# Delta stage of a hybrid block: the convolution moved behind the projections, rows normalised one iteration ahead, beta moved into the inverse

## What was changed

- The rows of group i+4 (not i+3) are normalised in iteration i, by a new `stage_v`: statistics on VectorE at slot 18 (before: 7), power on GpSimd at 20, normalisation on ScalarE at 29. Group 0 keeps slots 7, 8 and 9 of iteration -3.
- Transposes of the normalised rows go from slots 19 and 20 to 9 and 11, the two convolutions from 30 and 34 (21 and 40 for groups 1 and 2) to 13 and 16, their silu from 33 and 34 (21 and 40) to 14 and 17, for all groups. The slots of routing are as before: transposes of its rows on TensorE at 17, logits at 18, the choice on VectorE at 18.
- R is gone. Values go unscaled by ScalarE from PSUM into a tile `vk`, in a copy of their own beside that of keys and queries; normalised keys are written into the same tile, so TensorE takes both together. Beta instead stands on the diagonal of the inverse: it is transposed (128x32) and copied onto the diagonal (128x32). The factor -beta of the grams becomes one of two per head and half of the columns, the first -1 in part of the rows (`upper_half`).

```diff
-        kn = sb1("kn", [3, BPB, KW])
-        R = sb1("R", [2, BPB, HEADS, RH])
+        vk = sb1("vk", [3, CG, 3, 2, HEADS, DK])
...
-        nbeta = sb1("nbeta", [BPB, HEADS])
+        beta_p = sb1("beta_p", [C])
+        nbeta = sb1("nbeta", [BPB, HEADS, 2])
+        upper_half = sb1("upper_half", [2])
...
+        t_diag = bass.AP(tensor=t_p[:, :, :].tensor, offset=t_p[:, :, :].offset,
+                         ap=[list(t_p[:, :, :].ap[0]), [C + 1, C]])
...
-        L_VAR = 7
-        L_RSTD = 8
-        L_Y = 9
-        L_T = 19
-        L_CONV = ((30, 34), (21, 40))
-        L_H = ((33, 34), (21, 40))
+        L_VAR = (7, 18)
+        L_RSTD = (8, 20)
+        L_Y = (9, 29)
+        L_TAPS = 10
+        L_SETUP = 18
+        L_T = (9, 11)
+        L_CONV = (13, 16)
+        L_H = (14, 17)
...
-        def ramp(g):
-            return int(1 <= g <= 2)
+        def ahead(i, t, at):
+            return 0 if i == -3 and t == at[0] else i + 4 if 1 <= i + 4 < B and t == at[1] else None
...
-            def stage_l(g, t):
-                if t == L_RSTD:
+            def stage_v(i, t):
+                g = ahead(i, t, L_RSTD)
+                if g is not None:
                     pool.wait_ge(s("d_var"), g + 1)
                     power(rstd, shift).then_inc(s("d_rstd"), 1)
...
-                if t == L_VAR:
+            def stage_v(i, t):
+                g = ahead(i, t, L_VAR)
+                if g is not None:
                     ve.wait_ge(s(f"x_in{[k for k, (g0, g1) in enumerate(LOADS) if g0 <= g < g1][0]}"), 16 * B)
                     variances(g * BPB, BPB, "d_var", "d_y", g * BPB)
...
-                for k, (dst, c0, h0) in enumerate(((kn[:, g % 3], 0, 0), (qn[:, :, :], KW, HEADS))):
+                keys = vk[:, g % 3, :, 2]
+                queries = qn[:, :, :].rearrange("p (c n) (h d) -> p c n h d", c=CG, d=DK)
+                for k, (dst, c0, h0) in enumerate(((keys, 0, 0), (queries, KW, HEADS))):
                     if t == A_KN + k:
                         ve.wait_ge(s("d_rn"), g + 1)
-                        ve.tensor_tensor(dst.rearrange("p n (h d) -> p n h d", d=DK),
-                                         kqv[:, :, c0:c0 + KW].rearrange("p n (h d) -> p n h d", d=DK),
-                                         bc(rn[:, :, h0:h0 + HEADS], 3, DK), ALU.mult).then_inc(s("d_kn"), 1)
+                        ve.tensor_tensor(dst,
+                                         kqv[:, :, c0:c0 + KW].rearrange("p (c n) (h d) -> p c n h d", c=CG, d=DK),
+                                         bc(rn[:, :, h0:h0 + HEADS].rearrange("p (c n) h -> p c n h", c=CG), 4, DK), ALU.mult).then_inc(s("d_kn"), 1)
                 if t == A_RV:
-                    ve.tensor_scalar(beta[:, :, :], th[:, :, :], 0.5, 0.5, ALU.mult, ALU.add)
-                    marks["beta"] = ch.mark(ve.tensor_scalar(nbeta[:, :, :], th[:, :, :], -0.5, -0.5, ALU.mult, ALU.add))
-                for half in range(GPB):
-                    hb = slice(half * GB, (half + 1) * GB)
-                    if t == A_RV + half:
-                        ch.wait(marks["beta"])
-                        if g >= 2:
-                            ve.wait_ge(s("d_uwp"), (g - 1) * CG)
-                        ve.tensor_tensor(R[:, g % 2, hb, :, 0:DV],
-                                         kqv[:, hb, V0:V0 + HEADS * DV].rearrange("p n (h d) -> p n h d", d=DV),
-                                         bc(beta[:, hb, :], 3, DV), ALU.mult)
-                if t == A_RK:
-                    ve.wait_ge(s("d_kn"), 2 * g + 1)
-                    ve.tensor_tensor(R[:, g % 2, :, :, DV:RH], kn[:, g % 3].rearrange("p n (h d) -> p n h d", d=DK),
-                                     bc(beta[:, :, :], 3, DK), ALU.mult).then_inc(s("d_R"), 1)
+                    marks["beta"] = ch.mark(ve.tensor_scalar(beta[:, :, :], th[:, :, :], 0.5, 0.5, ALU.mult, ALU.add))
+                    ve.tensor_scalar(nbeta[:, :, :, 0], th[:, :, :], upper_half[:, 0:1], upper_half[:, 1:2], ALU.mult, ALU.add)
+                    ve.tensor_scalar(nbeta[:, :, :, 1], th[:, :, :], -0.5, -0.5, ALU.mult, ALU.add)\
+                        .then_inc(s("d_beta"), 1)
+                if t == A_RV + 1:
+                    ch.wait(marks["beta"])
+                    marks["beta_p"] = ch.mark(ve.transpose(beta_p[:, :], beta[:, :, :].rearrange("p n h -> p (n h)")))
                 if t in A_GRAM:
                     c = A_GRAM.index(t)
                     ve.wait_ge(s("d_gram"), g * CG + c + 1)
                     both = slice(2 * c, 2 * c + 2)
                     grams = ps[:, 0:4, 0:P].rearrange("p b (h z t) -> p b h z t", h=2, z=2)
-                    ve.tensor_tensor(n_c[:, both].rearrange("p n (a h) t -> p (n a) h t", h=2), grams[:, :, :, 0],
-                                     bc(nbeta[:, both].rearrange("p n (a h) -> p (n a) h", h=2), 3, C), ALU.mult)
+                    if c == 0:
+                        ve.wait_ge(s("d_beta"), g + 1)
+                    ve.tensor_tensor(n_c[:, both].rearrange("p n (a h) (z t) -> p (n a) h z t", h=2, z=2),
+                                     grams[:, :, :, 0].rearrange("p b h (z t) -> p b h z t", z=2),
+                                     bc(nbeta[:, both].rearrange("p n (a h) z -> p (n a) h z", h=2), 4, SUB), ALU.mult)
                     ve.tensor_tensor(gp[:, g % 3, both].rearrange("p n (a h) t -> p (n a) h t", h=2), grams[:, :, :, 1],
                                      bc(bc(m_p[:, :], 1, 2), 1, 4), ALU.mult).then_inc(s("d_gp"), 1)
...
                 i = t - B_INV + 1
                 if t == 0 and step == 0:
+                    ch.wait(marks["beta_p"])
+                    marks["ones"] = ch.mark(ve.tensor_copy(t_diag, beta_p[:, :]))
                     ve.wait_ge(s("d_gp"), (g + 1) * CG)
                     ve.transpose(n_p[:, :, :].rearrange("p i l -> p l i"), n_c[:, :, :, :].rearrange("p n h j -> p j (n h)")).then_inc(s("d_np"), 1)
                 if 1 <= i < SUB and step == 0:
                     if i == 1:
+                        ch.wait(marks["ones"])
...
-                    if 0 <= i + 3 < B:
-                        stage_l(i + 3, t)
+                    stage_v(i, t)
...
-            def stage_l(g, t):
-                if t == L_Y:
+            def stage_v(i, t):
+                g = ahead(i, t, L_Y)
+                if g is not None:
                     act.wait_ge(s("d_rstd"), g + 1)
                     normalise(g * BPB, lambda j: y[:, j, :], rstd, shift, "d_y")
+            def stage_l(g, t):
                 for r in range(2):
-                    if t == L_T + r:
+                    if t == L_T[r]:
                         act.wait_ge(s("d_T"), g * GPB + r + 1)
                         tile = ps[:, BK_A, :].rearrange("p (c j t) -> p c j t", c=CG, j=Q)
                         if g + 1 < B:
...
                             act.wait_ge(s("d_conv"), (g - 2) * GPB + r + 1)
                         act.copy(yT[:, g % 2, r, :, 3:3 + P].rearrange("p j (c t) -> p c j t", t=C), tile)\
                             .then_inc(s("d_yT"), 1)
-                    if t == L_H[ramp(g)][r]:
+                    if t == L_H[r]:
...
-                        act.wait_ge(s("d_R"), g)
+                        act.wait_ge(s("d_kn"), 2 * g)
+                        act.wait_ge(s("d_beta"), g)
+                        if g >= 3:
+                            act.wait_ge(s("d_uwp"), (g - 2) * CG)
                         if g >= 4:
                             act.wait_ge(s("d_og"), (g - 3) * GPB)
                     bank = (BK_A, BK_B)[n % 2]
-                    act.copy(kqv[:, n, :], ps[:, bank, 0:G0])
+                    act.copy(kqv[:, n, :], ps[:, bank, 0:KQ])
+                    act.copy(vk[:, g % 3, n // 2, 0:2, n % 2], ps[:, bank, V0:G0].rearrange("p (h z d) -> p z h d", z=2, d=DK))
...
-                r = t - L_T
-                if 0 <= r < 2:
+                if t in L_T:
+                    r = L_T.index(t)
                     for c in range(CG):
                         n = 2 * c + r
                         pe.wait_ge(s("d_y"), g * BPB + n + 1)
...
                         ins = pe.transpose(ps[:, BK_A, c * P:(c + 1) * P], y[:, n, :], ident[:, :])
                     ins.then_inc(s("d_T"), 1)
                 for r in range(2):
-                    if t == L_CONV[ramp(g)][r]:
+                    if t == L_CONV[r]:
                         pe.wait_ge(s("taps"), 1)
                         pe.wait_ge(s("d_yT"), g * GPB + GPB)
-                        pe.wait_ge(s("d_kqTs"), 2 * (g - 1) if ramp(g) and r == 0 else 2 * g)
+                        if g >= 2:
+                            pe.wait_ge(s("d_kqTs"), 2 * (g - 1))
...
-                        src = (kn[:, g % 3], qn[:, :, :])[z]
                         pe.wait_ge(s("d_kn"), 2 * g + z + 1)
-                        pe.wait_ge(s("d_yT"), min(g + 2, B) * GPB)
+                        pe.wait_ge(s("d_h"), min(g + 2, B) * GPB)
...
```

(45 more changed lines are left out.)

## The program it belongs to

```python
# x: (8, 1024, 128); four stages, each x = x + stage(layernorm(x))
# delta stage: H = 4 heads, dk = 16, dv = 32
h = silu(sum(conv_w[:, i] * xp[:, i:i + L, :] for i in range(4)))   # causal convolution of the normalised rows
q, k, v = h @ Wq, h @ Wk, h @ Wv          # by head; q and k l2-normalised
beta = sigmoid(h @ Wb)
# by head and chunk, with a state S carried from chunk to chunk:
kb = kc * bc[:, None]
A = jnp.tril(kb @ kc.T, -1)
U = solve_triangular(eye + A, vc * bc[:, None] - kb @ S, lower=True)
o = qc @ S + jnp.tril(qc @ kc.T) @ U
S = S + kc.T @ U
# then rms norm of o, gate g * sigmoid(g) with g = h @ Wg, and @ Wo
# the stages behind: a mixture of experts (top 2 of 8), a linear recurrence, the experts again
```

## The kernel as it stood

| what | value |
|---|---|
| time, median of 3 (range) | 1366.52 us (1366.06 to 1366.82) |
| profiled execution: its time, its span | 1372.05 us, 1370.0 us |
| busy over the span: TensorE, VectorE, ScalarE, GpSimd | 74%, 78%, 53%, 58% |
| mean granted TensorE clock, share of full speed | 0.798 |
| 237.5 to 296.3 us (one iteration, 58.8 us): TensorE, VectorE, ScalarE busy | 44.83, 54.14, 27.33 us |
| 29.2 to 68.7 us (iteration -2, 39.5 us): TensorE, VectorE, ScalarE busy | 25.41, 13.84, 15.98 us |

### Profiler output for the unedited kernel

The page is one execution under the profiler, slowest core; times in us unless marked ns, Lnnn a source line. Parts: engine busy times, 40 slices in busy tenths (PEclk is TensorE's granted clock), DMA queues, the critical chain, the costliest instruction groups (busy, mean ns, idle before and its releaser), DMA issues.

```text
span 1370.0 us, 33072 instructions
## 1 busy us (share of the span) xinstructions
PE 1007.4 (74%) x11963; PEld 737.2 (54%) x11963; DVE 1070.2 (78%) x3207; ACT 719.3 (53%) x1541; POOL 793.7 (58%) x670
## 2 busy tenths in 40 slices
PE   4657768677786565799999964676664599999950
PEld 2224455555555454588888852343333388788840
DVE  2386798989989884689888845998888589788845
ACT  3344353553534221567777744656665477777730
POOL 3332257566655516457777651268888757777650
PEclk9677778696876656699999985766676699999985
DMA  5100101111110102369788833122111669788839
GB/s 133 53 23 26 49 25 61 36 50 45 64 60 30 59 3 98 131 220 307 253 278 289 274 103 114 34 81 70 39 39 46 221 217 297 251 271 289 285 109 348
DMA packets 78625, 184.33 MB, mean 135 GB/s; under 512 B 16735, under 2 KB 44826, under 8 KB 68224
## 3 DMA queue, kind: packets, MB, share of 16 engines
q1 hardware_dynamic: 51280, 142.04, 31.0%
q0 software_dynamic: 17280, 35.70, 7.4%
q10 hardware_dynamic: 9904, 4.49, 1.2%
HBM read 131.20 MB, written 52.79 MB: 134 GB/s over the span
## 4 chain that ended last, share of the span: by engine, by line
PE 30%; DVE 23%; POOL 21%; issue 14%; ACT 6%; DMA 4%; SPq 1%; POOLq 0%; DVEq 0%; ACTq 0%
POOL xs L653 11%; POOL res L703 6%; PE ps L1739 6%; PE ps L1959 2%; PE ps L1961 2%; PE ps L1960 2%; DMA res<-orow,idt 2%; PE ps L1971 2%; PE ps L1973 2%; PE ps L1972 2%; DVE prod L829 2%; PE ps L1777 2%; DVE t_p L833 1%; PE ps L1797 1%; ACT y L1401 1%
## 5 line engine op out<-in xcount | busy, mean ns | idle before, releaser
L703 POOL DMA_INDIRECT res<-orow,idt x284 | 295.3, 1040 | 124.2 <-issue 81.8
L653 POOL DMA_INDIRECT xs<-ysc,slot_u x256 | 281.4, 1099 | 114.4 <-issue 73.9
L1149 DVE TENSOR_TENSOR hidl<-hidf,hidh 128x512 fp32r<-128x512 f32 (+1 forms) x320 | 198.6, 636 | 19.7 <-ACT hidh L1593 14.0
L1591 ACT ACTIVATE hidf<-ps,wb 128x512 f32<-128x512 f32 (+1 forms) x320 | 198.5, 655 | 5.7 <-PE ps L1961 4.9
L1959 PE MATMUL ps<-yTh,wb 128*128 128x512 f32 (+1 forms) x320 | 126.5, 395 | 0.0
L1971 PE MATMUL ps<-hidh,wb 128*128 128x512 f32 (+1 forms) x320 | 124.6, 389 | 0.0
L1961 PE MATMUL ps<-yTh,wb 128*128 128x512 f32 (+1 forms) x320 | 119.2, 373 | 0.0
L1960 PE MATMUL ps<-yTl,wb 128*128 128x512 f32 (+1 forms) x320 | 119.1, 372 | 0.0
L1973 PE MATMUL ps<-hidh,wb 128*128 128x512 f32 (+1 forms) x320 | 117.8, 368 | 0.0
L1972 PE MATMUL ps<-hidl,wb 128*128 128x512 f32 (+1 forms) x320 | 117.4, 367 | 0.0
L1601 ACT ACTIVATE out_t<-ps,wb 128x512 f32<-128x512 f32 (+1 forms) x80 | 51.4, 642 | 113.9 <-PE ps L1973 113.9
(11 more groups left out here) (293 smaller groups left out, 2567.4 us busy)
## 6 DMA issues: line engine op xcount, KB each, us to landing
wb<-wblob SPq DMA_DIRECT2D x80, 1032.0 KB
xt<-xs SPq DMA_DIRECT2D x62, 288.0 KB
wblob<-hl SPq DMA_DIRECT2D x16, 512.0 KB
fin<-res SPq DMA_DIRECT2D x14, 512.0 KB, 10.6
hidf<-res SPq DMA_DIRECT2D x10, 512.0 KB, 4.2
res<-orow,idt POOLq DMA_INDIRECT x284
xs<-ysc,slot_u POOLq DMA_INDIRECT x256
rs<-res SPq DMA_DIRECT2D x8, 512.0 KB, 4.4
```

The source lines that it names most:

```text
L653: pool.indirect_dma_start(xs[:, :], bass.IndirectOffsetOnAxis(slot_u[:, g % 2, k, n:n + 1], 0), ysc[:, g % 2, n, :], None).then_inc(s(f"mo ...
L703: pool.indirect_dma_start(res[m][:, :], bass.IndirectOffsetOnAxis(idt[:, t % IR, j:j + 1], 0), orow[:, t % OR, j, :], None, bounds_check=2 ...
L1149: ve.tensor_tensor(hidl[:, t % 2, c, 0:n], hidf[:, t % 2, c, 0:n], hidh[:, t % 2, c, 0:n].bitcast(F32), ALU.subtract)\
L1591: ins = act.activation(hidf[:, t % 2, c, 0:n], ps[:, c, 0:n], ACT.Gelu_apprx_tanh, bias=b_col)
```

## Forecast, written ahead of the run

The prediction took VectorE to bound the kernel where the change acts, with TensorE ending most of its waits. Terms of -9, -14, -9 and +28 us summed to -4 us: 1362 us, range 1343 to 1378 us.

## Measured

Change in run time: +1.4%.

| | before | changed |
|---|---|---|
| median (range of 4) | 1366.49 us (1366.06 to 1366.82) | 1385.97 us (1384.35 to 1389.05) |
| ratio, 95% interval | | 1.0142 [1.0124, 1.016] |
| span of the profiled execution | 1370.0 us | 1382.6 us |

What follows compares the result with a forecast made beforehand.

Steps and rivals of the forecast that it cites:

- 28 us of stall: At the routing's choice: VectorE stalls some 7 us behind both convolutions in each of four iterations, +28 us.
- 32 us of gains: The three forecast savings together: VectorE's work -9 us, waits at state products and grams -14 us, the two filling iterations -9 us.
- VectorE's work: Value and key products removed, three small operations added: nets 1.5 us in six VectorE-bound iterations, -9 us.
- Waits of state and grams: Convolution leaves TensorE slots 30 and 34, ahead of state products and grams: 2.8 us back in five iterations, -14 us.
- Filling the pipeline: In two filling iterations the second convolution goes under the power of the norms: 4.5 us twice, -9 us.
- its other side: Both convolutions at 5.46 us, VectorE stalling 10 us in each of four iterations: 1374 us; slower by over 0.2%, chance 0.36.

## Looking back

### Why the prediction was wrong

It forecast 1362 us with a range of 1343 to 1378 us; the kernel took 1385.97 us, 1.4% more than before. It named the stall that costs most, but both sides of its sum were off: 28 us of stall against 32 us of gains. Nearly none of those gains arrived.

**The main cause is where the convolutions went.** At slots 13 and 16 they stand on TensorE, which works in order, ahead of the transposes and logits of the routing, and VectorE's choice of experts waits for the logits. A kernel with the beta part (beta on the inverse's diagonal) and the normalisation ahead, but with the convolutions at their old slots, is at 1.0008 of the time before; with the convolutions moved as well, which is the change, it is at 1.0142. With the choice two slots later, so that VectorE computes statistics while the logits are on their way, the changed kernel is at 1.0042, and the choice's wait falls from 9.8 to 3.3 us. So some two thirds (8.5 of 13.4 us by medians) to three quarters (1.00 of 1.34 points of ratio) of the cost of the place goes with that stall. What the rest is stays open: with products added to keep TensorE's clock up the changed kernel is at 1.0064, but with these and the later choice together at 1.0094.

**The stall itself was put at 7 us in each of four iterations and measured 2.45 us, 9.8 us in all.** The price took a convolution at 3.63 to 5.46 us and had no term for a faster clock behind it. With two dense convolutions in front, TensorE had the full granted clock in this stretch (1.00 against 0.62): the convolutions took 3.67 us each, the transposes 0.60 and 0.66 us instead of 1.11 us, the logits 1.95 us instead of 3.58 us. Counted from the start of iteration 2, the logits ended only 1.5 us later than before (28.6 against 27.1 us), and VectorE, with less to do, was ready for them 1.4 us earlier (26.2 against 27.6 us). The Trainium skill (TensorE: Matmul & The Clock Gate, Part 1: The HAM clock gate) says that the array's default is the lower of its two clocks, 1.2 of 2.4 GHz, and that activity releases it; the trace agrees, with a clock that follows the convolutions to their new place.

**The failed step: 32 us of gains were booked as if VectorE's work and its old waits were the length of the iteration.**

- VectorE's work: -9 us forecast. The work did fall, from 268.6 to 261.4 us in iterations 1 to 5 with the beta part alone, but that kernel stands at 0.9987 [0.9967, 1.0007], no measurable gain: in its trace the wait for the state products grew from 7.3 to 14.4 us and that for the grams from 8.1 to 10.3 us. An engine that is busy 91% of an iteration (268.6 of 294.1 us) was not alone in setting its length.
- Waits of state and grams: -14 us forecast. The state's wait went from 7.3 us to none, and the grams' rose from 8.1 to 13.7 us. Together 1.7 us less. That the grams waited for the convolution isn't what the trace of before shows: in iteration 2 the second product of grams began at 283.44 us, behind the application of the inverse, which began at 282.68 us when VectorE had written the inverse (282.58 us), and the convolution had ended at 281.99 us. The grams stand at the end of the iteration, where the granted clock fell from 0.85 to 0.58 when the convolutions left. There the output product's eight matmuls took 2.06 us instead of 1.16 us, and the wait for it grew from 1.6 to 5.5 us. Products put there only to keep TensorE busy, in iterations 1 to 4, brought the two waits from 13.3 to 9.2 us in these, against 6.2 us before; what that is worth in time is open, since the profiled execution met slow convolutions elsewhere.
- Filling the pipeline: -9 us forecast. Iteration 1 starts 3.3 us earlier (167.0 against 170.3 us), but with the beta part alone 4.1 us earlier (166.2 us), so no gain of 9 us from the moved convolutions is seen. A small one couldn't be: four kernels that are alike up to there start it anywhere from 163.9 to 168.7 us.

**One cost was not in the sum.** Normalising the rows takes ScalarE 3.19 us, and at slot 9 no wait of VectorE for ScalarE showed. At slot 29 it stands ahead of the square of the output, and VectorE waits for the sum of squares 2.8 us in each of three iterations. The Trainium skill (the same page, section "Architectural detail: the array is 16× 32×32, not 1× 128×128") calls ScalarE's and VectorE's queues strictly first in, first out; the trace agrees: in iteration 2 the square starts as the eighth row block ends, at 280.8 us, though its input was written at 278.6 us. Normalisation ahead, added to the beta part, moved the ratio from 0.9987 to 1.0008, about 0.2 points, too little to tell from nothing (in the traces iterations 1 to 5 took 302.2 against 296.9 us). Moving it to another slot only moved the wait: at slot 36 it stood ahead of the weight cast, whose wait rose from 4.1 to 10.8 us, and the kernel stayed at 1.0112.

What the prediction named as its other side, both convolutions at the slow 5.46 us and a stall of 10 us, was not what happened: the loss came with fast convolutions and a stall a quarter as long.

### What to carry to other kernels

In a pipeline of fixed slots, ask of a moved block what stands directly behind it in each engine's order, and what the slack there is: here under half a microsecond at the choice, and no more at the square of the output. Time freed on a busy engine counts only if the next release it waits for moves as well, so size a gain by the waits that follow it, and test it by that part alone. Here the dense block of matmuls also carried TensorE's clock with it (0.62 to 1.00 where it came, 0.85 to 0.58 where it left): price what runs behind such a block, and what it leaves behind, from rows at the clock that each will have.

### What the runs showed of the hardware that was not expected

The same eight matmuls of a convolution took 3.67 us at a granted clock of 1.00 and 6.45 us at 0.57, and where they stood set the clock of their neighbours: logits 3.58 or 1.95 us, output product 1.16 or 2.06 us, at granted clocks of 0.62 or 1.00 in the stretch of the logits and 0.85 or 0.58 in that of the output product. Six unused products an iteration raised the granted clock of its last 20 us from about 0.6 to between 0.75 and 0.87.
